# Reordering the prologue of a two-layer graph network: x first, layer norm by parts, messages in rows

## The diff under test

- x is loaded first, in four parts of 512 nodes; the batch norm's vectors go between its first two parts, the edges' targets after it.
- The layer norm runs by the same four parts, and the reduction of the targets stands behind it on VectorE.
- Batch norm and relu read the turned blocks straight from PSUM; the plain copy to `YT` follows later.
- GpSimd multiplies the scale of the second batch norm into `w1g` and forms a row of shifts; the messages are then formed in rows (nodes on partitions), the shift by a matmul of one row of ones, and one relu writes `MROW`. The columns `MT`, the turning back and the VectorE copies are gone.
- The table is stored in four parts.
- Weights that the first steps don't use, and x transposed, are loaded behind those stores, ahead of the loop's own loads. The addition of xn to x transposed leaves the prologue: it becomes eight additions of 512 columns in the loop.

```diff
+            def ldx(c, a, b):
+
+                ld(ROW[:, a:b, :], A["x"][a * P:b * P, :].rearrange("(t p) d -> p t d", p=P), f"s_x{c}")
+
+            ldx(0, 0, 4)
+            ld(bnt_, A["bnv"], "s_bnl")
+            ldx(1, 4, 8)
+            ldx(2, 8, 12)
+            ldx(3, 12, NT - 1)
+            sp.wait_ge(S["s_zero"], 1)
+            ld(ROW[0:LAST, NT - 1, :], A["x"][(NT - 1) * P:N, :], "s_x3")
+            ld(rowv.rearrange("p v h -> p (v h)"), A["rowv"], "s_id")
+            ld(w1g.rearrange("p k h -> p (k h)"), A["w1g"], "s_id")
+            ld(ident, A["ident"], "s_id")
+            ld(ones, A["ones"], "s_id")
...
             ld(drI, A["dst_r"], "s_idx")
             ld(dstI, A["dst_l"], "s_idx")
-            sp.wait_ge(S["s_zero"], 1)
-            for c, (a, b) in enumerate(((0, 4), (4, 8), (8, NT - 1))):
-                ld(ROW[:, a:b, :], A["x"][a * P:b * P, :].rearrange("(t p) d -> p t d", p=P), f"s_x{c}")
-            ld(ROW[0:LAST, NT - 1, :], A["x"][(NT - 1) * P:N, :], "s_x2")
-            ld(bnt_, A["bnv"], "s_bnl")
-            ld(ident, A["ident"], "s_const")
+            ld(src[:, :], A["src_l"], "s_const")
             ld(iota8, A["iota8"], "s_const")
...
             ld(ewt[:, :], A["ew"], "s_const")
             ld(mask32, A["mask32"], "s_const")
-            ld(w1g.rearrange("p k h -> p (k h)"), A["w1g"], "s_const")
             for d_, n_ in ((kw1, "kw1"), (kb1c, "kb1c"), (idd, "idd"), (w2g, "w2g"), (wV[0:CH, :], "wV"),
                            (bq, "bq"), (b1c, "b1c"), (b2c, "b2c"), (bfc, "bfc"), (boc, "boc"),
                            (l1v.rearrange("p v c -> p (v c)"), "l1v"), (brc, "brc"), (fb1, "fb1"),
-                           (bkvr, "bkvr"), (gkv, "gkv"), (bkv, "bkv"),
-                           (wkv.rearrange("p k c -> p (k c)"), "wkv"), (wqT.rearrange("p k c -> p (k c)"), "wqT"),
+                           (bkvr, "bkvr"),
+                           (wkv.rearrange("p k c -> p (k c)"), "wkv"), (W2S.rearrange("p q j -> p (q j)"), "W2S")):
...
+                ld(d_, A[n_], "s_w0")
+
+            def store_messages(c):
+
+                sp.wait_ge(S["s_mrow"], c + 1)
+                sp.dma_start(mtab[4 * c * P:4 * (c + 1) * P, :].rearrange("(t p) h -> p t h", p=P),
+                             MROW[:, 4 * c:4 * c + 4, :]).then_inc(S["s_mtab"], 16)
+
+            for c in range(3):
+                store_messages(c)
+            sp.wait_ge(S["s_span"], 1)
+            sp.dma_start(lod.rearrange("(p q) -> p q", q=4), lohi[0:125, 0:4]).then_inc(S["s_lod"], 16)
+            store_messages(3)
+            sp.wait_ge(S["s_lod"], 16)
+            sp.dma_start(LO[:, :], lod.rearrange("(a n) -> a n", a=1).broadcast_to([P, ET])).then_inc(S["s_lo"], 16)
+            for d_, n_ in ((gkv, "gkv"), (bkv, "bkv"), (wqT.rearrange("p k c -> p (k c)"), "wqT"),
                            (w1m.rearrange("p k c -> p (k c)"), "w1m"), (w1p.rearrange("p k c -> p (k c)"), "w1p"),
                            (bu.rearrange("p k c -> p (k c)"), "bu"),
-                           (w2m.rearrange("p k c -> p (k c)"), "w2m"), (W2S.rearrange("p q j -> p (q j)"), "W2S"),
+                           (w2m.rearrange("p k c -> p (k c)"), "w2m"),
                            (wfT.rearrange("p k c -> p (k c)"), "wfT")):
-                ld(d_, A[n_], "s_w0")
+                ld(d_, A[n_], "s_xt")
             for k in range(2):
-                ld(XT[:, k, 0:N], A["xT"][k * P:(k + 1) * P, :], "s_w0")
-
-            sp.wait_ge(S["s_span"], 1)
-            sp.dma_start(lod.rearrange("(p q) -> p q", q=4), lohi[0:125, 0:4]).then_inc(S["s_lod"], 16)
-            sp.wait_ge(S["s_lod"], 16)
-            sp.dma_start(LO[:, :], lod.rearrange("(a n) -> a n", a=1).broadcast_to([P, ET])).then_inc(S["s_lo"], 16)
-
-            sp.wait_ge(S["s_mrow"], 2)
-            sp.dma_start(mtab.rearrange("(t p) h -> p t h", p=P), MROW).then_inc(S["s_mtab"], 16)
+                ld(XT[:, k, 0:N], A["xT"][k * P:(k + 1) * P, :], "s_xt")
...
             sp.wait_ge(colT[0], 8)
+            sp.wait_ge(S["s_lt"], 8)
             with sp.Fori(0, npass) as j:
...
         def _(pool):
+            def late(ins, n):
+
+                ins.then_inc(S["s_rw"], 1)
+                pool.wait_ge(S["s_rw"], n)
+
+            pool.wait_ge(S["s_id"], 64)
+            pool.tensor_scalar(rstd, rowv[:, 3, :], EPS, None, ALU.add).then_inc(S["s_rw"], 1)
+            pool.tensor_tensor(rbi, rowv[:, 4, :], rowv[:, 2, :], ALU.subtract)
+            pool.wait_ge(S["s_rw"], 3)
+            late(pool.tensor_tensor(rsc, rowv[:, 0, :], rstd, ALU.mult), 4)
+            late(pool.tensor_tensor(rbi, rbi, rsc, ALU.mult), 5)
+            pool.tensor_tensor(rbi, rbi, rowv[:, 1, :], ALU.add).then_inc(S["s_rw"], 1)
+            for k in range(2):
+                pool.tensor_tensor(w1g[:, k, :], w1g[:, k, :], rsc, ALU.mult).then_inc(S["s_rw"], 1)
             npass = vload(pool)
 
-            pool.wait_ge(S["s_mtab"], 16)
+            pool.wait_ge(S["s_const"], 16 * NLOAD["s_const"])
+            pool.wait_ge(S["s_mtab"], 64)
             with pool.Fori(0, npass) as j:
...
+            def root(c):
+
+                act.wait_ge(lnvar[0], c + 1)
+                act.activation(std[:, 4 * c:4 * c + 4], var[:, 4 * c:4 * c + 4], ACT.Sqrt).then_inc(lnstd[0], 1)
+
+            def message(c):
+
+                act.wait_ge(S["s_msg"], c + 1)
+                act.activation(MROW[:, 4 * c:4 * c + 4, :].rearrange("p t h -> p (t h)"), ps[:, 4 + c % 2, 0:4 * H],
+                               ACT.Relu).then_inc(S["s_mrow"], 1)
...
-            rows_and_std(0)
+            root(0)
+            act.wait_ge(S["s_rw"], 1)
+            act.activation(rstd, rstd, ACT.Sqrt).then_inc(S["s_rw"], 1)
+            root(1)
             act.wait_ge(S["s_bn"], 1)
-
-            def message(c):
-
-                act.wait_ge(S["s_msg"], c + 1)
-                act.activation(MT[:, 512 * c:512 * c + 512], ps[0:H, 4 + c, :], ACT.Relu, bias=bnb[0:H, 2:3],
-                               scale=bns[0:H, 2:3]).then_inc(S["s_mt"], 1)
-
             for c in range(4):
                 for k in range(2):
                     act.wait_ge(colT[0], 2 * c + k + 1)
-                    act.activation(YT[:, k, 512 * c:512 * c + 512], ps[:, 2 * c % 4 + k, :], ACT.Copy).then_inc(col[0], 1)
+                    act.activation(LT[:, k, 512 * c:512 * c + 512], ps[:, 2 * c % 4 + k, :], ACT.Relu,
+                                   bias=bnb[:, k:k + 1], scale=bns[:, k:k + 1]).then_inc(S["s_lt"], 1)
+                if c < 2:
+                    root(c + 2)
+                else:
+                    message(c - 2)
+                if c == 3:
+                    message(2)
+                    message(3)
                 for k in range(2):
-                    act.wait_ge(col[0], 2 * c + k + 1)
-                    act.activation(LT[:, k, 512 * c:512 * c + 512], YT[:, k, 512 * c:512 * c + 512], ACT.Relu,
-                                   bias=bnb[:, k:k + 1], scale=bns[:, k:k + 1]).then_inc(S["s_lt"], 1)
-                if c:
-                    message(c - 1)
-            message(3)
+                    act.activation(YT[:, k, 512 * c:512 * c + 512], ps[:, 2 * c % 4 + k, :],
+                                   ACT.Copy).then_inc(col[0], 1)
...
-            pe.wait_ge(S["s_const"], 16 * NLOAD["s_const"])
-            pe.wait_ge(S["s_idx"], 32)
-
-            pe.wait_ge(S["s_span"], 1)
-            pe.wait_ge(S["s_late"], 1)
-            for v in range(2):
-                tr = pe.transpose(ps[0:1, 7, v * P:v * P + 125], span[0:125, 2 * v:2 * v + 1], ident[0:125, 0:125])
-            tr.then_inc(S["s_span"], 1)
             def message(c):
 
                 pe.wait_ge(S["s_lt"], 2 * c + 2)
-                for k in range(2):
-                    mm = pe.matmul(ps[0:H, 4 + c, :], w1g[:, k, :], LT[:, k, 512 * c:512 * c + 512],
-                                   start=(k == 0), stop=(k == 1))
+                pe.wait_ge(S["s_rw"], 8)
+                if c >= 2:
+                    pe.wait_ge(S["s_mrow"], c - 1)
+                for t in range(4):
+                    o = ps[:, 4 + c % 2, t * H:(t + 1) * H]
+                    pe.matmul(o, ones[0:1, :], rbi[0:1, :], start=True, stop=False)
+                    for k in range(2):
+                        n = 4 * c + t
+                        mm = pe.matmul(o, LT[:, k, n * P:(n + 1) * P], w1g[:, k, :], start=False, stop=(k == 1))
                 mm.then_inc(S["s_msg"], 1)
 
+            pe.wait_ge(S["s_id"], 64)
...
-            pe.wait_ge(S["s_npass"], 1)
             message(3)
-            for i in range(2):
-                pe.wait_ge(S["s_mt"], 2 * i + 2)
-                for t in range(8):
-                    n = 8 * i + t
-                    tr = pe.transpose(ps[:, i, t * H:(t + 1) * H], MT[:, n * P:(n + 1) * P], ident[0:H, 0:H])
-                tr.then_inc(S["s_mtr"], 1)
+            pe.wait_ge(S["s_span"], 1)
+            pe.wait_ge(S["s_late"], 1)
```

(114 more changed lines are left out.)

## The program it belongs to

```python
xn = _layernorm(x, axis=-1)                       # 2000 x 256
x = x + _L0_gnn_ref(xn, ...) + _L0_mix_ref(xn[None], ...)[0]
...
def _L0_gnn_ref(x, edge_input, edge_list, edge_weight, w1, b1, ...):
    xn = _bn(x, g_in, be_in, m_in, v_in)
    layer_input = jax.nn.relu(xn)
    msg = layer_input[node_in] @ w1 + b1          # 256 -> 64
    msg = jax.nn.relu(_bn(msg, g_msg, be_msg, m_msg, v_msg))
    kern = jax.nn.relu(edge_input @ kw1 + kb1) @ kw2 + kb2
    kern = kern.reshape(-1, H + 1, H)
    msg = jnp.einsum('ejk,ek->ej', kern[:, 1:, :], msg) + kern[:, 0, :]
    update = jax.ops.segment_sum(msg * edge_weight[:, None], node_out, num_segments=N)
    ...
def _L0_mix_ref(x, ...):
    ...
    return h @ w2 + b2 + bias                     # bias is xn
```

## The kernel as it stood

| | before |
|---|---|
| median of 3 runs | 1563.85 us |
| the profiled execution | 1556.43 us |
| its span | 1554.6 us |
| PE busy in the span | 1277.3 us (82%) |
| POOL busy in the span | 956.2 us (62%) |
| DVE busy in the span | 943.1 us (61%) |
| ACT busy in the span | 570.9 us (37%) |
| first 45 us: PE, DVE, ACT busy | 15.65, 26.51, 14.20 us |
| first 45 us: share of the DMA engines | 0.73 |

### Its profile

One profiled execution on the slowest core, in us unless ns is written; L12 is line 12 of the kernel. 1 busy time (PEld: TensorE's weight loads), 2 busy tenths in 40 slices (PEclk: granted clock), 3 DMA queues, 4 the chain that ended last, 5 costly groups with the idle time before them and its releaser, 6 DMA issues.

```text
span 1554.6 us, 39735 instructions
## 1 busy us (share of the span) xinstructions
PE 1277.3 (82%) x13342; PEld 747.6 (48%) x13342; DVE 943.1 (61%) x2528; ACT 570.9 (37%) x1857; POOL 956.2 (62%) x1004
## 2 busy tenths in 40 slices
PE   3578788878888787875688898899888888986999
PEld 2245455555454465553344444444444444433567
DVE  5545555644344555544467776776777676758783
ACT  3233333333332333421343454445445432233520
POOL 0677777777777777730677777777777777730000
PEclk9698988989899999986699999999999999997999
DMA  7332323333233333314333333433333333420001
GB/s 229 101 88 69 86 70 87 75 82 81 75 88 76 88 76 102 102 41 183 107 107 111 108 114 114 114 112 113 112 111 111 113 113 113 113 88 1 1 17 36
DMA packets 80155, 144.87 MB, mean 93 GB/s; under 512 B 25530, under 2 KB 34266, under 8 KB 79448
## 3 DMA queue, kind: packets, MB, share of 16 engines
q0 software_dynamic: 40000, 81.98, 20.0%
q1 hardware_dynamic: 39960, 60.38, 13.0%
HBM read 136.04 MB, written 6.24 MB: 92 GB/s over the span
## 4 chain that ended last, share of the span: by engine, by line
PE 45%; POOL 16%; issue 15%; DVE 11%; DMA 7%; ACT 4%; DVEq 2%; SPq 0%; POOLq 0%; ACTq 0%; PEldq 0%
POOL ring L455 13%; PE ps L1087 6%; PE ps L1073 5%; PE ps L1060 5%; DMA ring<-mtab,src 5%; PE ps L871 4%; DVE arena L1551 4%; PE ps L1242 4%; PE ps L1233 4%; POOL arena L466 3%; PE ps L884 3%; PE ps L1109 3%; DVE arena L1549 2%; PE ps L1096 1%; ACT wfT L656 1%
## 5 line engine op out<-in xcount | busy, mean ns | idle before, releaser
L466 POOL DMA_INDIRECT arena<-utab,src x500 | 475.2, 950 | 227.0 <-issue 142.7
L455 POOL DMA_INDIRECT ring<-mtab,src x500 | 480.7, 961 | 196.5 <-issue 186.2
L1419 DVE TENSOR_TENSOR arena<-ps,ring 128x1024 f32<-128x1024 f32 x125 | 153.1, 1225 | 257.3 <-PE ps L871 246.0
L1551 DVE TENSOR_TENSOR arena<-ps,arena 128x768 f32<-128x768 f32 x250 | 226.5, 947 | 0.0
L644 ACT ACTIVATE arena<-ps 128x512 f32<-128x512 f32 x195 | 117.5, 603 | 271.9 <-PE ps L1060 265.0
L1073 PE MATMUL ps<-arena 64*128 64x256 f32 x1008 | 149.2, 416 | 72.5 <-DVE arena L1551 71.9
L1087 PE MATMUL ps<-arena 128*8 128x128 f32 (+1 forms) x4000 | 171.5, 315 | 0.0
L1073 PEld LDWEIGHTS ps<-arena 64*128 64x128 f32 x1008 | 90.2, 191 | 143.6 <-issue 103.9
L871 PE MATMUL ps<-arena,ring 128*64 128x128 f32 x2000 | 155.7, 304 | 0.0
L1060 PE MATMUL ps<-arena 64*64 64x256 f32 (+1 forms) x1560 | 139.4, 429 | 11.6 <-DMA arena<-in_rbf 6.8
L1087 PEld LDWEIGHTS ps<-arena 128*8 128x8 f32 x4000 | 99.9, 93 | 87.1 <-issue 61.2
(11 more groups left out here) (249 smaller groups left out, 1792.2 us busy)
## 6 DMA issues: line engine op xcount, KB each, us to landing
arena<-in_eaT SPq DMA_DIRECT2D x125, 256.0 KB
ring<-mtab,src POOLq DMA_INDIRECT x500
arena<-utab,src POOLq DMA_INDIRECT x500
arena<-in_rbf SPq DMA_DIRECT2D x132, 32.0 KB
utab<-arena SPq DMA_DIRECT2D x4, 512.0 KB
ring<-in_fw SPq DMA_DIRECT2D x2, 1024.0 KB, 6.6
XT<-in_xT SPq DMA_DIRECT2D x2, 1000.0 KB
out<-XT SPq DMA_DIRECT2D x15, 128.0 KB, 1.7
```

Source lines behind the costliest of these rows:

```text
L455: pool.indirect_dma_start(MR[:, n % 4, k, 0:H], None, mtab, bass.IndirectOffsetOnAxis(ap=src[:, 4 * n + k:4 * n + k + 1], axis=0)).then_in ...
L466: pool.indirect_dma_start(G1[:, n % NSLOT, k, :], None, utab, bass.IndirectOffsetOnAxis(ap=src[:, 4 * n + k:4 * n + k + 1], axis=0)).then_ ...
L1419: dve.tensor_tensor(RM[:, n % 2, :, :, :], ps[:, 1, 0:P].rearrange("p (t q) -> p t q", t=4).unsqueeze(3).broadcast_to([P, 4, KH, WIN]), SW ...
L1551: return dve.tensor_tensor(q[:, :, 3 * part - 2:3 * part + 1, :], tp[:, :, part + 1:part + 2, :].broadcast_to([P, 4, 3, H]), x[:, :, 1:4, ...
```

## Expected

A serial chain up to the first gather (44.92 us) was taken to bound the kernel; 6.5, 15, 7 and 4 us put that gather at 32.5, 12.4 earlier, less 0 to 2 for edge data: 1552 us, 1546 to 1560 in 8 of 10.

## On the chip

New time over old: 1.0058, so slower.

The changed kernel takes 1567.33 us (median of nine runs), the kernel before beside it 1560.04 us (median of nine). The ratio is 1.0058, with a 95% interval of 1.0041 to 1.0074: 0.6% slower, some 9 us. (The medians alone are 7.3 us apart. One of the nine runs of the changed kernel was disturbed, 2798.23 us; the ratio leaves it out.) The profiled execution of the changed kernel took 1569.7 us, its span is 1567.9 us.

A forecast was written before the change was run, and what follows sets the result against it.

The forecast's parts named there:

- the term for the stretch from the end of the layer norm to the last store: Layer norm's end to the store's issue: 7 us instead of 13.0, with parts flowing, no turning back, one relu per part.
- The chain bounds the kernel, so an earlier first gather moves the loop: Edge loop: nothing runs before the first gather, the loop mostly follows the gathers; 12.4 us earlier should move nearly all.
- The vectors land at about 6.5 us, the layer norm takes 15 and ends near 21.5: Prologue on VectorE: batch norm's vectors at 6.5 us instead of 12.80, layer norm about 15 us, ending near 21.5, not 26.71.
- From the last store to the first gather some 4 us: Store's issue to first gather: some 4 us for a quarter of the table instead of 5.2, giving 32.5 us.
- The late edge data costs 0 to 2 us: Loop start: edge data behind 4 MB lands at 41 to 43 us; buffers for 16 gathers cover about 20; costs 0 to 2.
- The eight additions of xn fall into waits of VectorE: Loop: the eight additions moved out of the prologue fall into VectorE's waits; no cost in us was put on them.
- The way to the other side: Loop start: late edge data, loop paced by consumers starts no earlier and pays the additions, 1568 us; chance of slower 0.04.

## Afterwards

### Why the prediction was wrong

**The main cause.** The step that failed is the term for the stretch from the end of the layer norm to the last store, put at 7 us: it took 27.5 us (22.01 to 49.52). It took ScalarE's work to be what this stretch waits for, counted the steps that fall away, and put no price on the work in rows on TensorE. With the nodes as stationary operand the messages became 96 instructions of 64 columns, each with its own weight load, at 1.66 us for the six of each block of 128 nodes, 26.6 us in all, where 16 instructions of 512 columns and a turning back had taken 9.3 us. Not all of it is their number: the rows ran at TensorE's lower clock (1.2 GHz; a part's eight transposes took 1.91 us between them), the columns mostly at the upper (2.4 GHz; 1.09 us). At 0.95 us, which a block took in a run where added matmuls of 512 columns, their results unused, had brought the clock up, sixteen would take 15.2 us; so of the 17 us some 11 are the clock and 6 the number, by estimate. TensorE was busy without a gap from 17.1 to 49.1 us, and the first gather waited for it: 52.74 us instead of 44.92. With the messages (and the scaling of their weights) put back in columns, and all else of the change kept, the first gather started at 34.7 us and the kernel took 1547.72 us, 0.55% less than the kernel before (1557.28 us beside it), where the rows took 0.58% more. With twelve of the sixteen shift matmuls spared, it took 1558.20 us, 0.12% more.

**The chain bounds the kernel, so an earlier first gather moves the loop: right.** Between the kernel with rows and the one with columns the first gather moved by 18.0 us, the last gather of the same loop by 17.4 us and the time by some 17.6 us (by the ratios to the kernel before); with fewer shift matmuls 7.5, 7.1 and 7.2 us.

**The vectors land at about 6.5 us, the layer norm takes 15 and ends near 21.5: the end is right, in part by luck.** They were used at 5.03 us, and it ended at 22.01, after 17.0 us: two errors that cancel. Of the 2.0 us too many, 1.8 are VectorE's wait and reciprocal for the scaling of `w1g`, which the sum leaves out: in the kernel with the messages put back in columns, without that scaling, it ended at 20.18, after 15.2 us. The stretch behind it took 9.9 us there (to 30.10), still 2.9 more than the 7.

**From the last store to the first gather some 4 us: near enough.** It took 3.2 us (49.52 to 52.74).

**The late edge data costs 0 to 2 us: too low.** It was said to land at 41 to 43 us; since its load is issued behind the stores and the 4 MB of later weights and transposed x, it moved with them and landed at 66.5 us, 13.8 us after the first gather. The buffers for sixteen gathers covered most of that, and one stall of 3.0 us was left. With the 4 MB issued early the kernel with rows took 1562.26 us, some 4 us less by the ratios, and its last gather came 3.6 us earlier. With columns the same move changed the time by no more than the spread (1547.17 against 1547.72 us), because it spared a stall of 4.2 us and made the first gather 4.0 us later. The Trainium skill ("DMA: Bandwidth & Descriptors", section "Queues, rings and completion order") says that SyncE has one row of rings and that descriptors are consumed in ring order on each DMA engine. The trace agrees: the edge data took 9.8 us from its issue behind the 4 MB, and with these issued early TensorE started on it 3.1 us after its issue (51.95 to 55.07).

**The eight additions of xn fall into waits of VectorE: nothing speaks against it.** No run took them back alone; with rows and the 4 MB early the first gather came 8.0 us later than before and the last of the loop only 5.7, so they leave no loss in sight there.

**The way to the other side** was said to be that edge data, ending at 1568 us. The time came out so by coincidence, not by that way: the edge data is the smaller part (some 4 us), TensorE's work the larger (some 18).

What should have shown it ahead are two lines of TensorE's timeline in the kernel before:

```profile
22.89 3.67 PE L811 MATMUL ps<-small,arena 128*128 128x128 f32 x16 [7.47 <-DVE arena L1271]
...
29.03 1.09 PE L811 MATMUL ps<-small,arena 128*128 128x128 f32 x8
```

The first sixteen transposes to columns took 0.23 us each with their weight loads, later ones 0.14; a transpose is one instruction here, a matmul two. Three matmuls of two instructions each for sixteen blocks are 22 us at the first price and 13 at the second. Either is more than the 7 us put for the whole stretch, even though the first part's share runs before the layer norm ends. The Trainium skill ("TensorE: Matmul & The Clock Gate", section "LDWEIGHTS (loading the stationary operand)") says that a weight load's time goes by the columns of the stationary operand, not by its rows. The trace agrees: the shift's weights, one row of 128 columns, took 0.25 us to load (0.50 for two), the product's, 128 rows of 128 columns, 0.23 us (0.93 for four). So the shift, two instructions with one row each, cost 0.62 us a block, against 1.04 for the product's four with 128 rows.

### What to carry to other kernels

Which operand is stationary sets the number of weight loads: with 2048 nodes and 64 outputs, nodes moving took 16 instructions and nodes stationary 64, and 32 more for the shift. Saving a turning back (1.4 us here) and a copy wasn't worth that; price the matmuls of a new form on TensorE before counting what it spares on other engines. And a constant added by a matmul of one row cost as much as a matmul of 128 rows, so add it once for several blocks: one matmul of 256 columns for four blocks, in place of four of 64, in each of the four parts brought the first gather forward by 7.5 us.

### What was not expected of the hardware

TensorE's clock fell while it was busy. With unused wide matmuls ahead, TensorE came to the upper clock (2.4 GHz) within 7.49 us of 512-column matmuls: their weight loads stood 0.85 us apart up to 8.4 us and 0.43 from 9.14 on. It kept that clock through the transposes of two parts and the first block of messages. Then the granted clock was 0.50 of full speed (1.2 GHz) in every window from 20 to 45 us, though TensorE's records fill 5.00 of each 5.00 us, mostly with instructions of 64 columns and their weight loads. A block of messages went from 0.94 to 1.66 us. A gap of 1.90 us stood shortly before that fall. With one more wide matmul ahead of each part there is no gap from 16.3 to 45 us, and the clock fell three times in that stretch: the transposes took 1.92 us at 21.86 after blocks of 0.95, and blocks slowed down again from 28.6 and from 35.4 us on. The wide matmuls between brought it back (0.84 and 0.79 of full speed in the windows at 25 and 30 us). A kernel whose messages are wide matmuls of 512 columns rose to the upper level between 17.2 and 19.7 us: its eight transposes took 1.97 us before and 1.10 after.

The Trainium skill ("TensorE: Matmul & The Clock Gate", section "Part 1: The HAM clock gate (the "warmup" mystery)") says that the lower clock is the default and that activity of the engine releases it. The trace agrees for the wide matmuls, behind which the clock rose. It doesn't for the messages in rows: in the changed kernel TensorE was busy without a gap for 32 us, and its transposes still took 1.91 us at 33.9 us.

The clock column also has to be read with the durations: in the changed kernel it prints 1.00 for all of the first 50 us, while the eight transposes take 1.91 us at 25.5 and at 33.9 us, as they do at a recorded 0.50 in the kernel with wide matmuls ahead, and 1.09 us where the clock is up. In the kernel with wide matmuls ahead it prints 1.00 from the start too, over the slow first ones as over the others.
